# Two transformer layers with cross-attention and mixture of experts: second-attention work moved to ScalarE and its first four steps placed between expert tiles

**Trace summary.** How to read it: one execution, slowest core, us unless ns; L and a number is a source line. 1 busy time by engine, 2 the same in 40 slices (tenths; PEclk the granted TensorE clock), 3 DMA queues, 4 the chain that set the end, 5 groups by cost and what they waited for, 6 DMA issues and landing times. The chain is left out here.

```text
span 1113.3 us, 40158 instructions
## 1 busy us (share of the span) xinstructions
PE 990.4 (89%) x13578; PEld 800.1 (72%) x13578; DVE 857.9 (77%) x2571; ACT 545.9 (49%) x1417; POOL 627.1 (56%) x1028
## 2 busy tenths in 40 slices
PE   4999999999899984688899996799999999899993
PEld 4677777777666762467698885678887888787882
DVE  0688999998988985453355554689999999899984
ACT  2455655655455551233355442345655655465554
POOL 2333433433587886455524454568777777677646
PEclk9999999999999997799899998899999999999997
DMA  3322222333333301234334442111111111111101
GB/s 81 79 57 47 48 58 58 82 100 80 87 102 102 100 31 51 71 112 126 105 120 136 141 138 84 37 36 37 36 35 37 36 37 37 31 36 37 34 21 32
DMA packets 106390, 75.54 MB, mean 68 GB/s; under 512 B 21360, under 2 KB 97776, under 8 KB 106224
## 3 DMA queue, kind: packets, MB, share of 16 engines
q1 hardware_dynamic: 98032, 56.55, 19.3%
q0 software_dynamic: 8192, 16.79, 4.9%
HBM read 39.75 MB, written 33.55 MB: 66 GB/s over the span
## 5 line engine op out<-in xcount | busy, mean ns | idle before, releaser
L1320 PE MATMUL PS<-arena 128*32 128x128 f32 (+5 forms) x9104 | 448.3, 290 | 44.0 <-DVE arena L1289 18.7
L706 ACT ACTIVATE arena<-PS 128x512 f32<-128x512 f32 (+4 forms) x736 | 269.8, 388 | 434.8 <-PE PS L1320 304.7
L1320 PEld LDWEIGHTS PS<-arena 128*32 128x32 f32 (+3 forms) x9104 | 367.9, 149 | 86.9 <-DVE arena L1289 28.7
L629 POOL DMA_INDIRECT moe_in<-moe_results,slot x128 | 129.1, 1009 | 156.2 <-PE PS L1320 76.6
L1320 PE MATMUL PS<-w,arena 128*128 x960 | 196.8, 323 | 18.0 <-ACT arena L773 11.9
L537 POOL DMA_INDIRECT moe_rows<-moe_in,slot x128 | 125.9, 984 | 74.7 <-issue 30.9
L1320 PEld LDWEIGHTS PS<-w,arena 128*128 128x128 f32 x960 | 137.4, 198 | 39.0 <-issue 27.3
L557 POOL TENSOR_TENSOR arena<-arena,minus_half 128x2 f32<-128x2 f32 (+1 forms) x69 | 47.5, 689 | 169.3 <-DVE arena L884 166.2
L1200 DVE TENSOR_TENSOR arena<-PS,b_rows 128x256 f32<-128x256 f32 x160 | 67.9, 424 | 88.1 <-PE PS L1320 67.3
L773 ACT ACTIVATE arena<-PS 128x256 f32<-128x256 f32 x160 | 61.4, 384 | 98.2 <-PE PS L1468 75.8
L1320 PE MATMUL PS<-wv_wo,arena 128*32 128x128 f32 (+1 forms) x1280 | 107.4, 350 | 0.7 <-ACT arena L706 0.7
(11 more groups left out here) (154 smaller groups left out, 1628.3 us busy)
## 6 DMA issues: line engine op xcount, KB each, us to landing
moe_rows<-zeros SPq DMA_DIRECT2D x64, 160.0 KB, 2.5
arena<-moe_rows SPq DMA_DIRECT2D x40, 256.0 KB
moe_results<-arena SPq DMA_DIRECT2D x40, 256.0 KB
residual<-in_x SPq DMA_DIRECT2D x64, 64.0 KB
w<-in_W SPq DMA_DIRECT2D x32, 128.0 KB
arena<-in_ctxC SPq DMA_DIRECT2D x64, 64.0 KB
out<-arena SPq DMA_DIRECT2D x64, 64.0 KB
arena<-in_ctxA SPq DMA_DIRECT2D x32, 112.0 KB
```

Source lines behind the costliest of these rows:

```text
L629: g.indirect_dma_start(out=gathered(b, k), out_offset=None, in_=ys_flat[b // CB][:, :], in_offset=bass.IndirectOffsetOnAxis(ap=POS[k][:, b ...
L706: A.activation(o, i, ACT.Copy).then_inc(s[done], 1)
L1320: return T.matmul(o, l, r, start=start, stop=stop)
```

**Old kernel.**

| | us |
|---|---|
| median of 3 runs | 1121.08 (1111.54 to 1122.43) |
| profiled execution, its time | 1115.03 |
| its span | 1113.3 |

**Computes.**

```python
def _layernorm(x, axis=-1, eps=1e-05):
    m = jnp.mean(x, axis=axis, keepdims=True)
    v = jnp.var(x, axis=axis, keepdims=True)
    return (x - m) / jnp.sqrt(v + eps)
...
# _L0_ffn_ref: 16 experts, each token is the weighted sum of its top 2
h = relu(x @ W1[e] + b1[e]); y = h @ W2[e] + b2[e]
# _L1_xattn_ref: 16 heads of 8
Q = query @ Wq + bq; K = key @ Wk + bk; V = value @ Wv + bv
attn = softmax(Q K^T / sqrt(8)); out = (attn @ V) @ Wo + bo
# _L1_ffn_ref
x_q = (x.astype(bf16) / s_in).astype(float8_e4m3fn)
k_q = (kernel / s_k).astype(float8_e4m3fn)
y = (x_q @ k_q * (s_in * s_k)).astype(bf16) + bias
...
x = x + jnp.tanh(g_xattn[0]) * _L0_xattn_ref(_layernorm(x), ctx_1024, ...)
x = x + jnp.tanh(g_ffn[0]) * _L0_ffn_ref(_layernorm(x), ...)
x = x + jnp.tanh(g_xattn[1]) * _L1_xattn_ref(_layernorm(x), ctx_1024, ctx_1024, ...)
x = x + jnp.tanh(g_ffn[1]) * _L1_ffn_ref(_layernorm(x), ...)
```

**Change tried.** In stage C the two normalisations of a block go from VectorE to ScalarE, as scale times x plus bias; VectorE computes the biases, minus mean times reciprocal root, for both in one small operation. ScalarE's product with the output gate and VectorE's sum become one operation of VectorE, one step sooner, so the pipeline has one step less. The loads of the first contexts are issued ahead of the last three stores of expert rows, and the output stores two loads sooner. VectorE and GpSimd do steps 0 to 3 of stage C (ScalarE steps 0 to 2) between the last tiles of stage B; GpSimd issues no gathers in them and keeps to two a step until step 25 instead of 17. ScalarE copies Q ahead of V.

```diff
--- before.py
+++ after.py
@@ -122,13 +122,14 @@
     BV_AT = 16
     TAIL = NKB * P
     LOOP0 = 16
-    LAST_LAG_A, LAST_LAG_B, LAST_LAG_C = 6, 6, 17
+    LAST_LAG_A, LAST_LAG_B, LAST_LAG_C = 6, 6, 16
     LOOPB = 32
     LEADC = LAST_LAG_C + 1
     TURN = 8
     PICK_LAG = 10
     EARLY = CB - CB // 4
-    ONE_A_STEP = 18
+    AHEAD = 4
+    ONE_A_STEP = 26
     ROUTE0 = CB + LAST_LAG_A
     ROUTE0 += -ROUTE0 % TURN
     COUNT_AT = CB + PICK_LAG
@@ -283,7 +284,7 @@
         xqT4 = [cc(D // 2).bitcast(BF16) for _ in range(2)]
         y4 = [cc(D // 2).bitcast(BF16) for _ in range(2)]
         y4b = [cc(D // 2).bitcast(BF16) for _ in range(2)]
-        obs = [cc(D) for _ in range(2)]
+        nbc = [cc(2) for _ in range(2)]
         ob = [cc(D) for _ in range(2)]
 
         cs = Carver()
@@ -302,10 +303,10 @@
             stats2 agg2 xn2_made XN_kept xT2_mm xT2_cp lg_mm lg_made
             ro ro_slots ro_row pick ro_e ro_cnt ro_et ro_done ro_exp scat_made0 scat_made1
             xs_loaded0 xs_loaded1 xsT_mm xsT_cp h_mm h_made hT_mm hT_cp y_mm y_made ys_stored0 ys_stored1
-            gy_made0 gy_made1 ctxc_loaded c_consts u_made x2_made x2b_made stats3 agg3 varc_made rsc_made xn3_made xT3_mm xT3_cp
+            gy_made0 gy_made1 ctxc_loaded c_consts u_made x2_made x2b_made stats3 agg3 varc_made rsc_made nb_made xn3_made xT3_mm xT3_cp
             QT_mm QT_cp KT_mm KB_made S1_mm mx1_made mxT_mm mxT_cp ST_mm exp1 V1_mm V1_cp den_mm rd1_made num_mm OT1_made
             Y1_mm x3_made stats4 agg4 xb4_made z4_made
-            m4_made c4_made t4_made q4_made n4_made xq4_made xqT_mm xqT_cp y4_mm y4_made y4b_made obs_made ob_made out_stored0 out_stored1""".split()
+            m4_made c4_made t4_made q4_made n4_made xq4_made xqT_mm xqT_cp y4_mm y4_made y4b_made ob_made out_stored0 out_stored1""".split()
         s = {n: sem(n) for n in names}
 
         block = ctx.enter_context(nc.Block())
@@ -329,6 +330,10 @@
             at = k * CB + b % CB
             return XN[:, at:at + 1, :].rearrange("q o d -> q (o d)")
 
+        def res(b):
+
+            return XR[:, bass.ds(b, 1), :].rearrange("q o d -> q (o d)")
+
         def row(ap, parts=P):
 
             return ap.rearrange("(o n) -> o n", o=1).to_broadcast([parts, ap.shape[0]])
@@ -347,9 +352,16 @@
                     (ROUTE0, ROUTE0 + TURN, True), (ROUTE0 + TURN, NB, False),
                     (NB, NB + LAST_LAG_A, True)]
 
-        def c_spans():
-
-            return [(0, CB, True), (CB, NB + LAST_LAG_C, True)]
+        def c_spans(first=0):
+
+            return [(first, CB, True), (CB, NB + LAST_LAG_C, True)]
+
+        def ahead_at(c):
+
+            return NCH * NT - 14 + 5 * (c - 1)
+
+        def ahead_step(c):
+            return Step(c, c % TURN, NB, per_turn=TURN)
 
         loads = [(wqT, a["WqT"]), (wkT, a["WkT"]), (gamma[:, :], col(a["gamma"])), (beta[:, :], col(a["beta"])),
                  (wvT, a["WvT"]), (woH, a["WoH"]),
@@ -463,12 +475,11 @@
                     for p in range(2):
                         load_group(c, turn * 2 + p, p)
                         store_group(c, turn * 2 + (p - 3), 1 - p)
-            for g in range(NCH * NG_B - 3, NCH * NG_B):
-                store_group(NCH - 1, g, g % 2)
-
             sp.wait_ge(s["lg_made"], NB)
             for b in range(4):
                 load_ctx(b, b)
+            for g in range(NCH * NG_B - 3, NCH * NG_B):
+                store_group(NCH - 1, g, g % 2)
 
             def store_out(b, p):
                 sp.wait_ge(s["ob_made"], b + 1)
@@ -479,11 +490,13 @@
 
             for b in range(4, 16):
                 load_ctx(b, b % 4)
+                if b >= 14:
+                    store_out(b - 14, b % 2)
             with sp.Fori(4, NB // 4) as turn:
                 for p in range(4):
                     load_ctx(turn * 4 + p, p)
-                    store_out(turn * 4 + (p - 16), p % 2)
-            for b in range(NB - 16, NB):
+                    store_out(turn * 4 + (p - 14), p % 2)
+            for b in range(NB - 14, NB):
                 store_out(b, b % 2)
             for p in range(2):
                 sp.wait_ge(s[f"out_stored{p}"], NB // 2 * 16)
@@ -631,14 +644,11 @@
 
             for p in range(2):
                 pool.wait_ge(s[f"ys_stored{p}"], NG_B // 2 * 16)
-            for i in range(2 * EARLY):
-
-                pool.wait_ge(s["xsT_mm"], NT + 8 + 3 * i // 2)
-                gather(i // 2, i % 2)
-
             def gathers_of(t):
 
-                n = 2 * EARLY + (2 * t if t < ONE_A_STEP else ONE_A_STEP + t)
+                if t < AHEAD:
+                    return []
+                n = 2 * EARLY + (2 * (t - AHEAD) if t < ONE_A_STEP else ONE_A_STEP - 2 * AHEAD + t)
                 return [(i // 2, i % 2) for i in range(n, n + (2 if t < ONE_A_STEP else 1)) if i < 2 * NB]
 
             def step_c(t):
@@ -655,7 +665,7 @@
                 if (b := t.at(15)) is not None:
                     p = t.par(15)
                     pool.wait_ge(s["y4_made"], b + 1)
-                    wait_free(pool, s["obs_made"], b - 1)
+                    wait_free(pool, s["ob_made"], b - 1)
                     g.tensor_tensor(y4b[p], y4[p], fbias[:, :], ALU.add).then_inc(s["y4b_made"], 1)
                 for b, k in gathers_of(t.value)[:-1]:
 
@@ -688,10 +698,20 @@
                     apart(pool)
                     g.tensor_tensor(rsc[t.par(0)][:, cols], vc[t.par(0)][:, cols], mhalf[:, cols], ALU.pow).then_inc(s["rsc_made"], 1)
 
-            for first, last, peeled in c_spans():
+            c = 0
+            for i in range(2 * EARLY):
+                tile = NT + 8 + 3 * i // 2
+                while c < AHEAD and ahead_at(c) <= tile:
+                    step_c(ahead_step(c))
+                    c += 1
+                pool.wait_ge(s["xsT_mm"], tile)
+                gather(i // 2, i % 2)
+            assert c == AHEAD
+
+            for first, last, peeled in c_spans(AHEAD):
 
                 def step(t):
-                    if t.value == CB - EARLY:
+                    if t.value == CB - EARLY + AHEAD:
                         for p in range(2):
                             pool.wait_ge(s[f"ys_stored{p}"], NCH * NG_B // 2 * 16)
                     step_c(t)
@@ -776,7 +796,6 @@
                     wait_edge(act, t, s["h_mm"], b - 1)
                     cp(xsT[t.par(0)], PS[:, t.par(0), 0:D], "xsT_cp")
 
-            run_steps(act, NCH * NT, 0, NCH * NT + LAST_LAG_B, True, step_b, LOOPB, LAST_LAG_B + 2)
             act.wait_ge(s["w1_loaded"], 16 * len(loads1))
 
             def step_c(t):
@@ -797,15 +816,20 @@
                     wait_edge(act, t, s["num_mm"], b - 1)
                     A.activation(PT1[t.par(6)].rearrange("q (g w) -> q g w", g=NG), PS[:, 4:4 + NG, 0:TAIL], ACT.Exp,
                                  scale=DH1 ** -0.5).then_inc(s["exp1"], 1)
+                if (b := t.at(4)) is not None:
+                    wait_edge(act, t, s["QT_mm"], b + 1)
+                    wait_edge(act, t, s["ST_mm"], b - 1)
+                    A.activation(QT1[t.par(4)], PS[:, 4, TAIL:], ACT.Identity, bias=bq1[:, 0:1]).then_inc(s["QT_cp"], 1)
+                if (b := t.at(2)) is not None:
+                    act.wait_ge(s["nb_made"], b + 1)
+                    wait_free(act, s["xT3_mm"], b - 1)
+                    A.activation(xn3[t.par(2)], res(b), ACT.Identity, bias=nbc[t.par(0)][:, 0:1],
+                                 scale=rsc[t.par(1)][:, 0:1]).then_inc(s["xn3_made"], 1)
                 if (b := t.at(6)) is not None:
                     act.wait_ge(s["V1_mm"], b + 1)
                     wait_edge(act, t, s["mxT_mm"], t.seen(5, 1))
                     wait_edge(act, t, s["num_mm"], b - 1)
                     cp(V1[t.par(6)], PS[:, 2, 0:TAIL], "V1_cp")
-                if (b := t.at(4)) is not None:
-                    wait_edge(act, t, s["QT_mm"], b + 1)
-                    wait_edge(act, t, s["ST_mm"], b - 1)
-                    A.activation(QT1[t.par(4)], PS[:, 4, TAIL:], ACT.Identity, bias=bq1[:, 0:1]).then_inc(s["QT_cp"], 1)
                 if (b := t.at(14)) is not None:
                     wait_edge(act, t, s["y4_mm"], b + 1)
                     wait_free(act, s["y4b_made"], b - 1)
@@ -814,16 +838,24 @@
                     wait_edge(act, t, s["mxT_mm"], b + 1)
                     wait_edge(act, t, s["V1_mm"], t.seen(6, 1))
                     A.activation(nmT1, PS[:, 2, TAIL:], ACT.Copy, scale=-1.0).then_inc(s["mxT_cp"], 1)
-                if (b := t.at(16)) is not None:
-                    act.wait_ge(s["y4b_made"], b + 1)
-                    wait_free(act, s["ob_made"], b - 1)
-                    A.activation(obs[t.par(16)], y4b[t.par(16)], ACT.Copy, scale=tg[:, 3:4]).then_inc(s["obs_made"], 1)
+                if (b := t.at(9)) is not None:
+                    act.wait_ge(s["nb_made"], b + 8)
+                    wait_free(act, s["z4_made"], b - 1)
```

(57 more changed lines are left out.)

**Predicted.** VectorE was taken to pace the second attention's full steps at 6.00 us, with the TensorE-reciprocal-product loop next at about 5.8 us. Sum: 8 + 5 + 1.5, about 14.5 us, from 1121.1 to about 1107 us, range 1098 to 1117 us.

**Outcome.** Run time went down by 1.5%.

| | us |
|---|---|
| before, median of 4 runs | 1117.44 (1111.54 to 1122.43) |
| changed, median of 4 runs | 1097.64 (1096.40 to 1098.73) |
| ratio | 0.9846, 95% interval 0.9812 to 0.9879 |
| changed, profiled execution: its time, its span | 1098.73, 1097.0 |

The changed kernel is 1.5% faster, 17 us by the ratio (the interval runs from 14 to 21 us). The medians of the table lie 19.8 us apart, as the four times of the kernel before spread over 11 us, and the spans of the two profiled executions 16.3 us. In the changed kernel's profile L1249 and L1270 are the two halves of the sum of expert rows (L1221 and L1243 before), L1265 the new small bias operation, L1301 the reciprocal (L1274 before), L1316 the product (L1289 before), and L826 and L844 the normalisations on ScalarE.

The account below looks back on a forecast made before the run.

Parts of the forecast that it names:

- The steps' pace: Stage C's one-gather steps: relieved VectorE falls behind the 5.77 us loop, winning 0.23 us in about 41 steps, 9 us.
- The steps with two gathers: Stage C's two-gather steps, lasting eight steps longer: no gain, as TensorE and GpSimd are full too; 1 us lost.
- The seam: Change from stage B to C: 7 us of first steps move between tiles, hold-up perhaps 2 us, gain 5.
- The end: End of stage C: one step less and one hop less in VectorE's last chain give 1.5 us.
- The way to a slower kernel: Tile stalls cost 10 us, eight two-gather steps 0.8 us each, rest saves 5: about 1133 us; slower by over 1%: 0.08.

**Why the prediction was right.**

The forecast was 14.5 us less, and 17 us were measured. The total was right, in part by luck: two of its three terms were off by 2 to 4 us in opposite directions. As a time the forecast was 1107 us, worked out from a kernel before of 1121.1 us; the changed kernel's median of 1097.64 us lies just below the stated range of 1098 to 1117 us, and 0.9846 of 1121.1 us is 1103.8 us.

The gain has two main causes. Stage C's first four steps and first context loads moved into the end of stage B, and the traces differ by 8.8 us there. And without its two normalisations VectorE no longer holds up the steps with one gather, which fell from 5.99 to 5.79 us, 6.8 us in all. Putting only the normalisations back cost the most, 11.4 us by the medians and 8.6 us by the traces; putting only the four steps back cost 4.7 and 3.5 us, and issuing only the context loads later 3.0 and 1.8 us.

**The steps' pace.** It was said that VectorE sets the pace of the one-gather steps at 6.00 us, and that without the two normalisations the loop through TensorE, reciprocal and product would take over at about 5.8 us, so that only the excess counts. This was right: with the normalisations put back on VectorE, and nothing else, the steps took 5.99 us again instead of 5.79 us, and the kernel 1108.9 us instead of 1097.5 us. That they are now limited by the loop is seen in TensorE's weight loads. In the kernel before and in the changed kernel:

```profile
870.03 1.90 PEld L1320 LDWEIGHTS PS<-arena 128*32 128x32 f32 x72
```

```profile
901.57 1.90 PEld L1354 LDWEIGHTS PS<-arena 128*32 128x32 f32 x72
```

The reciprocal needs the denominators, which come out of this block. Before, it started 1.72 us after the block did (871.75 us), in the changed kernel 1.58 us (903.15 us). In the steps near the end of the kernel before, where VectorE waits idle for TensorE, it is also 1.58 us (1071.17 to 1072.75 us). So the reciprocal now starts as soon as its data is there. This holds beyond the two steps shown: from step 27 to step 61 the distance is 1.58 to 1.60 us in 32 of 35 steps of the changed kernel, while its median is 1.82 us in the kernel before and 1.80 us with the normalisations put back. From this we infer that a still lighter VectorE would win little in these steps; no run tried it.

The term was put at 9 us, 0.23 us for each of about 41 steps, and 6.8 us were gained. Three things make the difference. The count was too high: the changed kernel has 36 steps with one gather (26 to 61), and the five after them, which had run at about 5.8 us before as well, gained 0.02 us together, 1.1 us less than counted. The excess was 0.21 and not 0.23 us, 0.7 us less over 36 steps. And some steps are disturbed and longer in both kernels. In the changed one seven are longer, five by 0.1 to 0.4 us and two, next to each other, by 1.6 and 2.2 us, so that the 36 steps took 4.8 us more than 36 times 5.79 us; the same 36 steps before took 4.0 us more than 36 times 6.00 us, 0.8 us less. The two long ones are there in both (8.21 and 7.20 us before, 7.94 and 7.36 us after), and in both the first of them has GpSimd issue its gather late. In the kernel before and in the changed kernel:

```profile
959.71 1.09 POOL L629 DMA_INDIRECT moe_in<-moe_results,slot  x1 [4.20 <-issue]
```

```profile
947.88 1.09 POOL L642 DMA_INDIRECT moe_in<-moe_results,slot  x1 [3.96 <-issue]
```

GpSimd stands about 4 us before it for nothing that the profile shows. What holds it is open.

What VectorE gets back was also priced too low. The small product for the biases was estimated at 0.15 us; it took 0.33 us in these steps. This did not change the outcome, as VectorE still came out ahead of the loop.

**The steps with two gathers.** It was said that these would gain nothing, and that eight more of them would cost 1 us. That they gain nothing was right: steps 7 to 18 took 66.9 us before and 66.7 us after. The eight more cost 1.6 us: the kernel with its four steps behind the tiles changed from 6.04 to 5.79 us at step 18, where it goes from two gathers a step to one, and the changed kernel did so at step 26. TensorE's weight loads of the changed kernel in a two-gather step, and of the other kernel at the same step, with one gather:

```profile
795.28 1.25 PEld L1354 LDWEIGHTS PS<-arena 128*32 128x32 f32 x48
796.81 0.66 PEld L1354 LDWEIGHTS PS<-arena 128*32 128x32 f32 x24 [0.28 <-issue]
```

```profile
789.59 1.90 PEld L1354 LDWEIGHTS PS<-arena 128*32 128x32 f32 x72
```

The block that yields the denominators has a gap of 0.28 us in its middle when a second gather is in the step, and the step is 0.25 us longer. What holds TensorE there the profile does not name ("issue"), and it was not tried further.

**The seam.** It was said that 7 us of first steps move between the tiles, that VectorE's in-order work holds the tiles up by 2 us, and that 5 us remain. The size of the term was wrong, 8.8 us were gained, and the step that failed is the hold-up. Moving the steps was worth 7.0 us (with them put back, step 7's reciprocal started at 713.2 instead of 706.2 us), and the last tile was not later: 686.7 us with the steps between the tiles, 687.3 us without. Tiles 150 to 153 were 4 to 5 us late when the traces are laid beside each other, but the kernel without the move then lost 5 us in two waits that follow each other, 2.76 and 2.33 us. The changed kernel had its longest wait, 2.50 us, earlier and lost only 1.25 us there. TensorE's clock differs behind these waits. Busy times of 683 to 688 us, the last tiles, of the kernel before and then of the changed kernel:

```profile
683.00:688.00 5.00, 4.64 (x20) 4.37 (x20) 1.95 (x7) 1.21 (x4) 0.00 (x0) 0.50 0.17 56
```

```profile
683.00:688.00 5.00, 4.04 (x26) 3.13 (x25) 2.67 (x10) 1.78 (x5) 0.00 (x0) 1.00 0.24 71
```

The clock is the third number from the end. Before, TensorE had been busy 1.1 of the 3 us ahead of this stretch and then ran at 0.50, its lower level; in the changed kernel it had been busy all 3 us and ran at 1.00. With the four steps put back it was 0.66. Why stage B stalls there is open, and so it is luck that the late tiles cost nothing in the end: the forecast had no reason for it. A second part was left out of the sum altogether: the context loads issued ahead of the last stores. With the stores first, TensorE waited 1.91 us for the context and the kernel took 1100.5 us instead of 1097.5 us. It was also said that TensorE is nearly idle in the 7 us of first steps; it was busy 0.3 us of the first 4 (688 to 692 us) and 2.3 us of the next 4.

**The end.** It was put at 1.5 us, one step less and one hop less in the last chain. From the last reciprocal to the end the span took 21.0 us before and 19.7 us after, 1.3 us less.

**The way to a slower kernel** that was named, stalls between tiles that cost 10 us and lower TensorE's clock, did not occur. From 660 us to 687 us the granted clock was 1.00, where it was 0.90 in the kernel before, and the eight further steps with two gathers took 48.5 instead of 47.8 us, 0.1 us longer each and not 0.8. The stretch behind the tiles was better supplied than without the move:

```profile
687.00:706.00 19.00, 14.97 (x222) 11.20 (x225) 11.04 (x32) 7.95 (x20) 10.20 (x14) 0.82 0.15 40
```

```profile
687.00:706.00 19.00, 10.71 (x108) 7.23 (x106) 12.47 (x42) 4.58 (x12) 12.62 (x18) 0.64 0.15 42
```

These are the busy times of 687 to 706 us, again with the clock third from the end, of the changed kernel and then of the kernel with the four steps put back behind the tiles. TensorE is busy 15.0 instead of 10.7 us, at a granted clock of 0.82 instead of 0.64, between its two levels of 1.2 and 2.4 GHz.

**What to carry to other kernels.**

Price the relief of a saturated engine by the next loop, not by the operations taken away: read that loop's length from steps of the same kernel in which the engine already waits (here 5.77 us), and count only the excess, over the steps in which the engine does set the pace. Cut a stage change into parts, by a landmark that occurs once a step, before judging a sum: a right total can hide terms that are off in opposite directions. At a change of stage, list every engine's first input and the queue that it stands in; here a load that waited behind the last stores of the old stage cost TensorE 1.9 us.

**What the runs showed of the hardware.**

VectorE stayed as busy in the records after it had been relieved. Busy times of 860 to 940 us, of the kernel before and then of the changed kernel (the third pair behind the comma is VectorE's):

```profile
860.00:940.00 80.00, 74.36 (x1821) 64.22 (x1825) 79.79 (x244) 45.14 (x119) 57.84 (x106) 1.00 0.13 37
```

```profile
860.00:940.00 80.00, 77.09 (x1884) 65.88 (x1888) 78.65 (x236) 54.58 (x140) 58.55 (x110) 1.00 0.14 37
```

79.8 of 80 us became 78.7 us, though two operations of about 0.5 us left every step. Others had grown: the second half of the sum of expert rows, 370 ns before (760 to 1060 us), took 583 ns, and the new operation on 128x2 numbers 334 ns, where its 128x1 form takes 150 ns in the first steps; an operation on 128x128 integers went from 296 to 447 ns (830 to 1030 us). In the changed kernel's timeline the sum starts while an operation of GpSimd is under way:

```profile
900.91 0.45 POOL L663 TENSOR_TENSOR residual<-residual,bo 128x128 f32<-128x128 f32 x1
...
901.30 0.59 DVE L1270 SCALAR_TENSOR_TENSOR residual<-moe_in,gate_w,arena 128x128 f32<-128x128 f32 x1
...
901.33 0.42 POOL L669 TENSOR_TENSOR arena<-arena,ffn_bias 128x128 bf16<-128x128 bf16 x1
```

In the kernel before the order was mostly the other way round: the sum came first and GpSimd's next operation (L670) was the long one, 567 ns in the mean (830 to 1030 us) against 462 ns in the changed kernel. One such step:

```profile
870.31 0.34 DVE L1243 SCALAR_TENSOR_TENSOR residual<-moe_in,gate_w,arena 128x128 f32<-128x128 f32 x1
...
870.38 0.59 POOL L670 TENSOR_TENSOR arena<-arena 128x128 f32<-128x128 f32 x1
```

The Trainium skill, page "SBUF — State Buffer", section "SBUF: two separate sides", says that VectorE and GpSimd share one pair of ports under an exclusive lock, which an operation of VectorE with two inputs from SBUF needs against one of GpSimd that reads SBUF, and that the loser waits for the whole instruction. The traces agree. The sum is an operation with such inputs. From 830 to 1030 us it started while an operation of GpSimd was under way in 33 of 34 steps of the changed kernel and took 580 ns there; in the kernel before that was so in 5 of 33 steps, at 550 ns, and in the other 28 it took 340 ns. No run here took GpSimd's work away to show it. Either way a busy share near 100% did not mean that VectorE set the pace: the distance from the start of TensorE's block to the reciprocal did show it, 1.82 us in the median before and 1.59 us after.
